# Late tiles' transposes and router logits moved behind the first tile's gate inputs, and w1 and w3 loaded on a second queue

## What was changed

w1 and w3 go from SyncE's queue to the head of ScalarE's queue, ahead of the router's loads. The split of w1 and w3 on VectorE is put ahead of the early logits, which TensorE now computes after the second unit of the first pair; 8 more filler products stand in their old place. The transposes of late x leave the rounds of the experts: they, the late logits and what follows from these stand behind the projection of tile 0, among the first units of the second pair. The weights' transposes are dealt out anew over the rounds. A scratch tile of the logits moves from `x1T` to `later_sig`, and three waits are changed to suit.

```diff
-        ROUND_TR = [[], [("w", 0), ("w", 1)], [("w", 2), ("w", 3)], [("w", 4), ("x", 2), ("x", 3)],
-                    [("w", 5), ("x", 4), ("x", 5), ("x", 6)], [("w", 6), ("x", 7), ("x", 8), ("x", 9)],
-                    [("x", 10), ("x", 11), ("x", 12)], [("x", 13), ("x", 14), ("x", 15)]]
-        GROUPS = HEAD_TR + sum(ROUND_TR, [])
+        ROUND_TR = [[], [("w", 0), ("w", 1)], [], [("w", 2), ("w", 3)], [("w", 4), ("w", 5)], [("w", 6)], [], []]
+        LATE_TR = [[("x", i) for i in at] for at in ((2, 3), (4, 5, 6), (7, 8, 9), (10, 11, 12), (13, 14, 15))]
+        GROUPS = HEAD_TR + sum(ROUND_TR + LATE_TR, [])
...
+        def in_round(e):
+
+            sizes = [len(HEAD_TR)] + [len(r) for r in ROUND_TR + LATE_TR]
+            return range(sum(sizes[:e + 1]), sum(sizes[:e + 2]))
...
-        lgT = [spent[:, NG * RW:NG * RW + 2 * C], x1T[:, :, :, :].rearrange("p n k t -> p (n k t)")]
+        lgT = [spent[:, NG * RW:NG * RW + 2 * C], later_sig[:, 0:2, :].rearrange("p u t -> p (u t)")]
...
# SyncE
-            sp.dma_start(w1_raw, w1.rearrange("(k p) h -> p k h", p=P)).then_inc(ld_w13, 16)
-            sp.dma_start(w3_raw, w3.rearrange("(k p) h -> p k h", p=P)).then_inc(ld_w13, 16)
...
# ScalarE
+            act.dma_start(w1_raw, w1.rearrange("(k p) h -> p k h", p=P)).then_inc(ld_w13, 16)
+            act.dma_start(w3_raw, w3.rearrange("(k p) h -> p k h", p=P)).then_inc(ld_w13, 16)
             act.dma_start(rw_sb[:, :, :], router_w.rearrange("(k p) e -> p k e", p=P)).then_inc(ld_router, 16)
...
             split_w13()
-            sigmoid(0, slice(0, EARLY))
             consume_up(0, 0)
             consume_up(0, 1)
+            sigmoid(0, slice(0, EARLY))
...
+            copy_x1T(0)
+            copy_x1T(1)
+            for place in range(NSH):
+                consume_up(1, place)
+                take_round(NE + place)
+            take_round(NE + NSH)
             act.wait_ge(lg_done, 1)
             act.activation(lgT[0], lg_ps[0][:, :], ACT.Copy).then_inc(lgT_ready[0], 1)
-            copy_x1T(0)
-            copy_x1T(1)
             sigmoid(1, slice(EARLY, NT))
             act.wait_ge(consts_ready, 1)
             act.activation(gelu_of_zero[:, :], zeros[:, 0:1], ACT.Gelu).then_inc(gelu_loaded, 1)
-            for place in range(NSH):
-                consume_up(1, place)
             act.wait_ge(xs_first, 16 * NG)
             seed_r(0, 0)
...
# VectorE
             split_x(0)
+            split_w13()
             dve.wait_ge(ld_router, LDR)
...
+            shared(0, 0)
+            shared(0, 1)
             dve.wait_ge(logits_done, 1)
             link(dve.tensor_copy(rbase[:, :], misc[:, NT * NE:(NT + 1) * NE]))
             add_base(0, slice(0, EARLY))
-            split_w13()
-            shared(0, 0)
-            shared(0, 1)
...
-                if e == 3:
+                if e == 4:
                     gate_biases()
...
-            dve.wait_ge(lg_done, 2)
-            dve.tensor_copy(lgT[1], lg_ps[1][:, :]).then_inc(lgT_ready[1], 1)
-            accumulate(0, NE - 1)
-            accumulate(1, NE - 1)
-            add_base(1, slice(EARLY, NT))
-            accumulate(0, NE)
-            accumulate(1, NE)
+            for e in (NE - 1, NE):
+                accumulate(0, e)
+                accumulate(1, e)
             for q in range(GATES):
                 add_bias(0, q)
             for u in range(NSH):
                 shared(1, u)
+                take_round(NE + u)
+            take_round(NE + NSH)
+            dve.wait_ge(lg_done, 2)
+            dve.tensor_copy(lgT[1], lg_ps[1][:, :]).then_inc(lgT_ready[1], 1)
+            add_base(1, slice(EARLY, NT))
...
# TensorE
             for m in range(len(HEAD_TR)):
                 transposes(m)
-            early_logits()
+            warm(8)
             for place in range(NSH):
                 unit(0, place)
+                if place == 1:
+                    early_logits()
...
-            late_logits()
-            whole_down(0, NE - 1)
-            whole_down(1, NE - 1)
-            logits_by_token()
-            whole_down(0, NE)
-            whole_down(1, NE)
+            for e in (NE - 1, NE):
+                whole_down(0, e)
+                whole_down(1, e)
             transpose_x1(0)
             transpose_x1(1)
             for q in range(GATES):
                 for k in range(KC):
                     project(0, q, k)
+            up_begin = GAP1[SPAN - FIRST_STEP - TS].start
+            for place in range(NSH):
+                unit(1, place)
+                for _ in LATE_TR[place]:
+                    transposes(m)
+                    m += 1
+            for at in range(UP_MM * NSH, up_begin):
+                up(1, at)
+            for _ in LATE_TR[NSH]:
+                transposes(m)
+                m += 1
+            late_logits()
+            logits_by_token()
             set_bits()
-            for m in range(GAP1[SPAN - FIRST_STEP - TS].start):
-                up(1, m)
             for q in range(2):
                 for k in range(KC):
                     project(1, q, k)
```

More of the change, by code:

```diff
@@ L440, in take_round @@
             def take_round(e):
-                for m in range(sum((len(r) for r in ROUND_TR[:e]), len(HEAD_TR)), sum((len(r) for r in ROUND_TR[:e + 1]), len(HEAD_TR))):
+                for m in in_round(e):
                     if m % 2 == 0:
@@ L903, in logits_by_token @@
             def logits_by_token():
-                pe.wait_ge(logits_ready, 1)
+                pe.wait_ge(xp_ready, GATES)
                 for h in range(2):
@@ L980, in transpose_x1 @@
                 if t < 2:
-                    pe.wait_ge(logits_ready, 2)
+                    pe.wait_ge(logits_ready, 1)
                 elif t % 2 == 0:
@@ L996, in project @@
                         pe.wait_ge(xp_ready, GATES * t)
+                    if q == 0 and t == 1:
+                        pe.wait_ge(logits_ready, 2)
                     if q == 1 and t % 2 == 1 and t > 1:
```

## The program it belongs to

```python
shared = silu(xf @ w1) * (xf @ w3) @ w2
s = sigmoid(concat([xf, tf], -1) @ router_W)          # tf: the sequence's cond
_, topk_idx = top_k(s + router_bias, 2)
h = gelu(einsum('nc,ech->enh', xf, W1e))
y = einsum('enh,ehc->enc', h, W2e)
x = x + (shared + einsum('ne,enc->nc', combine, y)) / 3   # combine: shares of the two chosen
# GRU over the 512 positions, h0 = cond
Z = sigmoid(xz + H @ Whz.T + bhz);  R = sigmoid(xr + H @ Whr.T + bhr)
H_tilda = tanh(xh + R * H @ Whh.T + bhh)
H = Z * H + (1 - Z) * H_tilda
out = x + H @ Whq.T + bhq
```

## The kernel as it stood

| what | us |
|---|---|
| median of 3 runs | 1378.18 |
| lowest, highest | 1373.06, 1378.83 |
| profiled execution, own time | 1376.52 |
| profiled execution, span | 1374.7 |
| PE busy in the span | 1339.6 (97%) |
| DVE busy, ACT busy | 1015.2 (74%), 812.6 (59%) |

### Profiler output for the unedited kernel

One profiled execution on the slowest core, in us unless ns is written; L12 is line 12 of the kernel. 1 busy time (PEld: TensorE's weight loads), 2 busy tenths in 40 slices (PEclk: granted clock), 3 DMA queues, 4 the chain that ended last, 5 costly groups with the idle time before them and its releaser, 6 DMA issues.

```text
span 1374.7 us, 83244 instructions
## 1 busy us (share of the span) xinstructions
PE 1339.6 (97%) x35586; PEld 915.3 (67%) x35586; DVE 1015.2 (74%) x5795; ACT 812.6 (59%) x4399; POOL 7.3 (1%) x26
## 2 busy tenths in 40 slices
PE   7899999999999999999999999999999999999998
PEld 6566666666676666766666666666666666666554
DVE  3448877777777777777777777777777777777655
ACT  4236666666666666566666666566666666666554
POOL 1000000000000000000000000000000000000000
PEclk8999999999999999999999999999999999999999
DMA  9310110111101020101102011100101111010110
GB/s 265 111 32 17 25 34 10 42 19 43 19 25 31 10 49 12 43 19 29 27 10 52 10 42 19 30 25 18 44 10 42 19 31 25 21 40 10 42 20 11
DMA packets 43400, 47.56 MB, mean 35 GB/s; under 512 B 7192, under 2 KB 38424, under 8 KB 43032
## 3 DMA queue, kind: packets, MB, share of 16 engines
q1 hardware_dynamic: 42224, 42.10, 12.2%
q10 hardware_dynamic: 808, 0.15, 0.1%
HBM read 25.46 MB, written 16.78 MB: 31 GB/s over the span
## 4 chain that ended last, share of the span: by engine, by line
PE 89%; SPq 3%; DVE 3%; ACT 3%; issue 1%; DMA 0%
PE up_ps L950 25%; PE zc_bank L1048 22%; PE dn_ps L923 20%; PE r_bank L1048 12%; PE aux L923 4%; PE misc L923 4%; PE up_ps L923 2%; SPq L343 1%; DVE t_rT L803 1%; SPq L362 1%; DVE rhT L806 1%; ACT t_r L556 1%; ACT x1T L514 1%; ACT t_h L574 1%; SPq L355 1%
## 5 line engine op out<-in xcount | busy, mean ns | idle before, releaser
L574 ACT ACTIVATE t_h<-zc_bank 128x32 f32<-128x32 f32 x1024 | 146.2, 195 | 250.3 <-PE zc_bank L1048 250.3
L556 ACT ACTIVATE t_r<-r_bank 128x32 f32<-128x32 f32 x1024 | 146.7, 195 | 221.7 <-PE r_bank L1048 210.3
L923 PE MATMUL dn_ps<-we_sb,hid_e 128*32 128x256 f32 x4096 | 271.4, 380 | 1.3 <-issue 1.3
L1048 PEld LDWEIGHTS r_bank<-whT,hist 128*8 128x8 f32 x8192 | 119.8, 88 | 190.0 <-DVE hist L827 184.7
L824 DVE STREAM_TRANSPOSE terms<-t_h 128x32 f32<-128x32 f32 x1024 | 156.5, 192 | 112.7 <-ACT t_h L574 105.9
L803 DVE STREAM_TRANSPOSE t_rT<-t_r 128x32 f32<-128x32 f32 x1024 | 156.3, 191 | 105.2 <-ACT t_r L556 70.0
L1048 PE MATMUL zc_bank<-whT,rhT 128*8 128x64 f32 x8192 | 212.3, 219 | 10.1 <-DVE rhT L806 8.6
L1048 PE MATMUL r_bank<-whT,hist 128*8 128x64 f32 x8192 | 213.0, 220 | 2.5 <-DVE hist L827 0.8
L1048 PE MATMUL zc_bank<-whT,hist 128*8 128x64 f32 x8192 | 210.2, 219 | 0.0
L1048 PEld LDWEIGHTS zc_bank<-whT,rhT 128*8 128x8 f32 x8192 | 132.7, 88 | 96.8 <-ACT t_z L558 28.0
L950 PE MATMUL up_ps<-x_high,we_low 128*128 128x256 f32 x512 | 157.9, 308 | 0.0
(11 more groups left out here) (128 smaller groups left out, 1688.1 us busy)
## 6 DMA issues: line engine op xcount, KB each, us to landing
gate_inputs_by_token<-gru_raw SPq DMA_DIRECT2D x32, 384.0 KB, 2.3
gru_raw<-gate_inputs_by_token SPq DMA_DIRECT2D x256, 48.0 KB
x_all<-in_x SPq DMA_DIRECT2D x32, 128.0 KB
out<-gru_raw SPq DMA_DIRECT2D x32, 128.0 KB
x_all<-in_L_cond_W1e SPq DMA_DIRECT2D x1, 2048.0 KB, 12.9
we_sb<-in_L_cond_W2e SPq DMA_DIRECT2D x1, 2048.0 KB, 13.5
xT_all<-in_L_cond_w SPq DMA_DIRECT2D x2, 512.0 KB, 7.0
w_sb<-in_L_cond_w SPq DMA_DIRECT2D x1, 512.0 KB, 7.9
```

What stands on the lines that cost most here:

```text
L556: act.activation(t_r[:, i, :], r_ps[:, i * Q:(i + 1) * Q], ACT.Tanh, scale=0.5).then_inc(tr_ready, 1)
L574: act.activation(t_h[:, i, :], c_ps[:, i * Q:(i + 1) * Q], ACT.Tanh, scale=-1.0).then_inc(th_ready, 1)
L923: done = pe.matmul(ps[Q * j:Q * (j + 1), col:col + cols], lhsT[:, Q * j:Q * (j + 1)], rhs, start=first, stop=last, tile_position=(0, Q * j ...
L1048: done = pe.matmul(ps[Q * j:Q * j + B, :], lhsT[:, k, :], whT[:, gate, k, j * GW:(j + 1) * GW], start=False, stop=(k == NI - 1), tile_posi ...
```

## On the chip

About level: a run takes 0.45% less time than it did.

The changed kernel takes 1370.77 us (median of 19 runs, 1367.82 to 1375.36) against 1376.59 us of the kernel before in the same series (19 runs, 1372.89 to 1381.8). The ratio is 0.9955, with a 95% interval of 0.9944 to 0.9967: 0.45% faster, 5.8 us by the medians.

The account below looks back on a forecast made before the run. TensorE was taken to set the pace in the prologue, with the 512 steps behind it only shifting. Gains 8.1 + 2.6 less 3.8 gave 6.9 us, plus 1 us for small waits: 1370 us, range 1363 to 1377.

Parts of the forecast that it names:

- The wait and its clock: Prologue, transposes of late x: 6.1 us wait and about 2 us lost to lower clock behind it both go; 8.1 us.
- The head: Start of the kernel: earlier split of w1 and w3 moves first unit 3.8 us forward; net gain 2.6 us.
- the silent one: Head: unstated assumption that the first four tiles of x land as before; given no size.
- way to the other side: Head: x lands 3 us later; before first step evacuations and logits-to-seeds expose 9, not 3.8: 1379 us; same 0.35, slower 0.05.
- The early logits between the units: Head: the early logits return between units and cost about 2.2 us if the clock is up by then.
- The clock: Window from 20 to 30 us: part of the time at low clock, about 1 us, comes back.
- The cost of bunching: Late transposes and logits ahead of the first step: three costs, about 2, 0.8 and 1 us; 3.8 us.
- The evacuations: Bunched late transposes: evacuations of 0.69 us in two banks hold them back by about 1 us.
- The copies of the logits: Late logits, just ahead of the first step: their copies are exposed for about 0.8 us.
- The chain of table loads, sigmoid and seeds: Ahead of the first step, behind the late logits: covered only by the second tile's projection; costs about 2 us.
- small waits around the old logits: Around the logits' old place: small waits go, 1 us added to the summed gain.

Follow-up runs that it names:

- late part alone: Changed kernel with all of the head as before, so only the late tiles' transposes and logits are moved; ratio 0.9952 (0.9934 to 0.997) to the kernel before.

## Review

### Why the time fell by 5.8 us, and which term was wrong

**The main cause.** In the kernel before, TensorE stood 6.12 us in front of a transpose in the expert rounds whose tiles of x were still loading, and then ran about 4 us at half clock. The change puts these transposes behind the projection of the first tile, when all of x has landed. The lines of the kernel before show the wait, and a product behind it at half clock (0.41 us, against 0.28 at full clock):

```profile
56.80 1.09 PE L875 MATMUL zc_bank<-ident,x_all 128*128 128x128 f32 x4 [6.12 <-DMA x_all<-in_x]
...
57.90 0.41 PE L950 MATMUL up_ps<-x_low,we_high 128*128 128x256 f32 x1
```

With the change's late part alone the kernel took 0.9952 of the time before (0.9934 to 0.997), the same as with the whole change (0.9955, 0.9944 to 0.9967), and the first step of the recurrence came at 92.30 us against 92.23. With only the wait taken out of the kernel before (the same transposes, reading tiles that had landed, so that the late logits are those of other tiles) the first step came at 90.65 us in place of 98.59, so wait and clock together were worth 8 us.

**The wait and its clock: right.** The prediction gave 6.1 us to the wait and 2 us to the clock behind it, 8.1 us; the kernel before without this wait gives 8.1, counted from the start of the expert units. The chain of waits that ended last would not have led there by its shares alone: over the whole kernel that wait is 0.4% of the span. The waits and the timeline of the stretch did, and the clock column of the same window gave the second term.

**The head: wrong.** The prediction expected 2.6 us from starting the first unit 3.8 us earlier. The first unit moved by 0.17 us, and the four units of the head with their logits ended 0.1 us earlier (26.89 us against 27.00). The step that failed is the silent one, that the first four tiles of x would land as before. With w1 and w3 on a second queue, x shares the DMA engines with them from the start: the first transpose, which started at 9.01 us, started at 12.23. With w1 and w3 alone put back on the first queue it started at 9.70 us, and the first unit at 16.10 in place of 18.62. Putting them back also moves the experts' weights back, which the change issues right behind x (at 3.65 us, against 4.57 before, behind w1 and w3). By 12.2 us the first queue had moved 1.46 MB, of which x is 0.52, so these weights took engine time from x too; their share was not measured apart. Even with the loads put back the first unit came 2.7 us earlier than before and not 3.8: the first group of transposes started 0.7 us later there than in the kernel before, and took 1.12 us in place of 0.66. The prediction had this as the first half of its way to the other side, at 3 us; it was the case here, and it cost the head and not the whole gain.

The Trainium skill, "DMA: Bandwidth & Descriptors", section "Rules for kernel authors", says of spreading DMAs over several issuing engines that they "all run on the same 16 DMA engines and interleave". The trace agrees: ScalarE's queue moved 1.20 MB in the first 13 us, in place of 0.15 before, and x, issued at the same time as before, was ready for the first transpose 3.2 us later.

The two other terms of the head are closer. The early logits between the units took 2.16 us (21.57 to 23.73 us), as the prediction's 2.2 us had it. The clock gave more than the 1 us expected: the four units without the logits took 8.21 us before (18.79 to 27.00) and 6.11 us after (18.62 to 26.89, less 2.16), 2.1 us. The 8 filler products have the larger part in it: without them, in the one execution that there is, the products of the first units took 0.41 us in place of 0.28, and the first two units 4.46 us in place of 2.95, 1.5 us more. The first step came 2.63 us later (94.86 us); the rest of this is a fall of the clock behind the early logits, which came in one execution with the fillers too. So the head ends even: 0.2 + 2.1 - 2.2 us.

**The cost of bunching: half right.** The prediction gave 3.8 us to three costs. The evacuations, which copy each group of transposes out of its bank, hold back the bunched transposes by 1.96 us (0.25, 1.11, 0.25 and 0.35 us in front of four groups), twice the 1 us expected. The longest comes where VectorE has two evacuations and the hidden units of the shared expert to do:

```profile
76.81 0.66 PE L882 MATMUL zc_bank<-ident,x_all 128*128 128x128 f32 x4 [1.11 <-DVE xT_all L615]
```

The copies of the logits, forecast at 0.8 us, cost nothing. The chain of table loads, sigmoid and seeds (the copies of the first step's gate inputs into their banks), forecast at 2 us, cost about 0.25 us. The end of the chain in the changed kernel, ScalarE first and TensorE behind:

```profile
86.74 1.28 ACT L453 ACT_TABLE_LOAD   x1
90.15 0.39 ACT L453 ACTIVATE score<-logits 128x224 f32<-128x224 f32 x1 [2.12 <-DVE logits L626]
90.56 1.28 ACT L548 ACT_TABLE_LOAD   x1
91.86 0.20 ACT L548 ACTIVATE gelu_of_zero<-zeros 128x1 f32<-128x1 f32 x1
91.97 0.21 ACT L497 ACTIVATE r_bank<-gru_raw 128x64 f32<-128x64 f32 x1
...
91.12 1.07 PE L930 MATMUL aux<-wxT,x1T 128*32 128x256 f32 x16
92.23 0.41 PE L1057 MATMUL r_bank<-whT,hist 128*8 128x64 f32 x16
```

The first of the two table loads is done at 88.02 us, while ScalarE waits for the logits anyway. The prediction put both behind the logits. The rest ends with the seed of `r_bank` at 92.18 us, and the first step starts at 92.23, 1.11 us behind the start of the last projection. In the kernel before, where the seeds were ready in time, these starts lie 0.86 us apart (97.73 and 98.59 us). So the seeds are already the limit by about 0.25 us, and a faster stretch on TensorE ahead of them would gain nothing.

**The sum.** From the start of the expert units to the first step the change takes 6.25 us away (71.59 us before, 65.34 after): 8.1 for wait and clock, less 1.96 for the evacuations, less 0.25 for the seeds, less 0.6 for another mix of waits in the rounds (1.15 us for an accumulation, in place of 0.57 us for an evacuation). The 0.9 us that are left may be the transposes themselves, which stand 0.36 to 0.44 us apart when bunched and stood 0.49 to 0.60 us apart between the second products of the experts; this was read off a few groups and not tested. The split between this and the evacuations is uncertain: by the starts of the groups, 0.85 to 1.71 us apart at the four holds and 0.43 otherwise, the evacuations cost 2.6 us and 1.6 us are left. Beside the prediction's terms: 8.1 as forecast, 0.1 for the head in place of 2.6, costs of 2.8 in place of 3.8, and 0.9, of another kind, in place of the 1 us added for small waits around the old logits, which makes 6.3 us where 7.9 were forecast. Costs that did not arise made up for less than half of the head's miss. That the forecast of 1370 us lies within 1 us of the measured 1370.77 is in part luck: the gain was put about 1.6 us too high, and the time that it was taken from, 1378.18 us (the median of three runs), lies 1.6 us above the 1376.59 us of the later 19.

**Open.** With w1 and w3 back on the first queue the timed ratio is 0.9923 (0.9905 to 0.9941), but the trace of one execution shows the first step only 1.3 us earlier than with the whole change, with a fall of the clock behind the early logits. How often the clock falls there is not known.

### What to carry to other kernels

A long wait of TensorE can be paid twice, once as idle time and once as half clock behind it, as the wait of 6.12 us was here; behind the waits of 1.11 and 1.15 us of the changed kernel the granted clock stayed at 1.00. Read both from the window of the wait, and look for other work that could stand in its place. A second queue changes the order in which data arrives: in the first 9 us it brought more data here (1.76 MB against 1.23), but less of the first queue's (0.64 MB against 1.08), on which x stood. So before a load is moved to one, ask which earlier load it will now delay. When work is bunched, look at the engine that empties the banks, and check which table loads can run inside a wait.

### What the runs showed that was not expected

Sixteen products of 8 columns and four more between full ones (the early logits, about 2.2 us) were followed by the lower clock in two executions, one without the fillers and one with w1 and w3 back on the first queue (the units' products 0.41 us long behind them, with 0.28 ahead) and not in the changed kernel's own, where the units behind them kept 0.28 us. What decides it stays open.

The Trainium skill, "TensorE: Matmul & The Clock Gate", section "What's actually happening", has a clock gate that passes a share of the pulses by how busy the array has been. The rise during the fillers, which run from 14.51 to 17.60 us in the changed kernel, agrees with that: the granted clock is 0.50 from 11 to 16 us and 1.00 from 17 us on.

The granted clock of the records can disagree with the products early in a run. In the kernel without the fillers the window from 10 to 20 us reads 1.00:

```profile
10.00:20.00 10.00, 3.98 (x17) 3.37 (x18) 3.80 (x6) 3.50 (x5) 0.00 (x0) 1.00 1.09 333
```

The units' products in that window take 0.41 us, as at the lower clock. Where a term hangs on the clock, the length of the products is the better witness.
